# Score products of a vision tower, issued by stationary width instead of by group

## The diff under test

The twenty-four products of `score` are the same, with the same operands and destinations; their order is another. Before, a group issued all its products: far 2, near 2, far 1, near 1, far 0, near 0. After, far 2 (width 80) of all four groups is issued first, then near 2 and far 1 (34 and 48) of all, then near 1, far 0 and near 0 (32, 16, 32) of all. The two signals to VectorE stand behind the last product of groups 1 and 3, as before.

```diff
                 for g in range(GROUPS):
-                    dst = bank[6 + g // 2][:, (g % 2) * 2 * GT:(g % 2 + 1) * 2 * GT].rearrange(
-                        "p (h t) -> p h t", h=2)
-                    for j in reversed(range(SPANS)):
-                        k0, n = SPAN_T * j, SPAN_TOKENS[j]
-
-                        n_far = n if j else SPAN_T // 2
-                        pe.matmul(dst[0:FAR_KEYS[j], :, k0:k0 + n_far], k_far[j][:, g, :],
-                                  q_dec[:, :, g * GT + k0:g * GT + k0 + n_far], start=True, stop=True)
-
-                        mm = pe.matmul(dst[k0:k0 + n, :, k0 + SPAN_T // 2:k0 + n], k_near[:, g, k0:k0 + n],
-                                       near_queries(slice(0, P), slice(0, 2), j)[:, :, g, :], start=True, stop=True)
+                    far(g, 2)
+                for g in range(GROUPS):
+                    near(g, 2)
+                    far(g, 1)
+                for g in range(GROUPS):
+                    near(g, 1)
+                    far(g, 0)
+                    mm = near(g, 0)
                     if g % 2:
                         mm.then_inc(s_scores, 1)
```

More of the change, by code:

```diff
@@ L516, in score, with far, near @@
                 pe.wait_ge(s_masked, 2 * it + 2)
-                for g in range(GROUPS):
-                    dst = bank[6 + g // 2][:, (g % 2) * 2 * GT:(g % 2 + 1) * 2 * GT].rearrange(
-                        "p (h t) -> p h t", h=2)
-                    for j in reversed(range(SPANS)):
-                        k0, n = SPAN_T * j, SPAN_TOKENS[j]
-                        n_far = n if j else SPAN_T // 2
-                        pe.matmul(dst[0:FAR_KEYS[j], :, k0:k0 + n_far], k_far[j][:, g, :],
-                                  q_dec[:, :, g * GT + k0:g * GT + k0 + n_far], start=True, stop=True)
-                        mm = pe.matmul(dst[k0:k0 + n, :, k0 + SPAN_T // 2:k0 + n], k_near[:, g, k0:k0 + n],
-                                       near_queries(slice(0, P), slice(0, 2), j)[:, :, g, :], start=True, stop=True)
+                dst = [bank[6 + g // 2][:, (g % 2) * 2 * GT:(g % 2 + 1) * 2 * GT].rearrange("p (h t) -> p h t", h=2)
+                       for g in range(GROUPS)]
+                def far(g, j):
+                    k0 = SPAN_T * j
+                    n_far = SPAN_TOKENS[j] if j else SPAN_T // 2
+                    return pe.matmul(dst[g][0:FAR_KEYS[j], :, k0:k0 + n_far], k_far[j][:, g, :],
+                                     q_dec[:, :, g * GT + k0:g * GT + k0 + n_far], start=True, stop=True)
+                def near(g, j):
+                    k0, n = SPAN_T * j, SPAN_TOKENS[j]
+                    return pe.matmul(dst[g][k0:k0 + n, :, k0 + SPAN_T // 2:k0 + n], k_near[:, g, k0:k0 + n],
+                                     near_queries(slice(0, P), slice(0, 2), j)[:, :, g, :], start=True, stop=True)
+                for g in range(GROUPS):
+                    far(g, 2)
[6 more added lines that the diff above has]
+                    mm = near(g, 0)
                     if g % 2:
```

## What the kernel has to compute

```python
def step(h, qkv):
    q, k, v = qkv
    h = alpha[None, :, :, None] * h + k[:, :, :, None] * v[:, :, None, :]
    o = jnp.einsum('bhi,bhij->bhj', q, h)
    return (h, o)
_, o = jax.lax.scan(step, h0, qkv_t)
o = jnp.moveaxis(o, 0, 1) * gate
```

## Baseline

| what | us |
|---|---|
| median of 3 runs (841.8 to 842.15) | 842.04 |
| span of the profiled execution | 839.9 |
| TensorE busy with matmuls | 813.4 (97%) |
| TensorE loading weights | 770.7 (92%) |
| VectorE busy | 510.4 (61%) |
| ScalarE busy | 290.2 (35%) |
| far products, L524, 768 instructions | 98.5 |
| near products, L527, 768 instructions | 71.4 |

### Its profile

The page is one execution under the profiler, slowest core; times in us unless marked ns, Lnnn a source line. Parts: engine busy times, 40 slices in busy tenths (PEclk is TensorE's granted clock), DMA queues, the critical chain, the costliest instruction groups (busy, mean ns, idle before and its releaser), DMA issues.

```text
span 839.9 us, 16812 instructions
## 1 busy us (share of the span) xinstructions
PE 813.4 (97%) x5960; PEld 770.7 (92%) x5960; DVE 510.4 (61%) x1279; ACT 290.2 (35%) x567; POOL 255.0 (30%) x228
## 2 busy tenths in 40 slices
PE   6869999999999999999899999999999999999998
PEld 6758888888888888898899999999999999999998
DVE  5875665666656667348955555555565555555554
ACT  5561121121121211486433333333333333333332
POOL 4650201202013200781532333233323323332332
PEclk9988999999999999999999999999999999999999
DMA  7300000000000200100122322322322233222222
GB/s 245 132 26 2 26 2 26 25 0 25 0 0 0 101 2 2 38 1 2 43 82 103 107 84 69 107 101 95 97 70 99 95 99 109 78 75 104 68 59 96
DMA packets 25908, 52.37 MB, mean 62 GB/s; under 512 B 3344, under 2 KB 20624, under 8 KB 25872
## 3 DMA queue, kind: packets, MB, share of 16 engines
q1 hardware_dynamic: 25872, 51.90, 19.0%
HBM read 50.08 MB, written 1.81 MB: 62 GB/s over the span
## 4 chain that ended last, share of the span: by engine, by line
PE 88%; DVE 7%; ACT 1%; POOL 1%; issue 1%; DMA 1%; SPq 0%; DVEq 0%; ACTq 0%
PE bank L424 24%; PE bank L425 23%; PE bank L426 23%; PE bank L524 6%; PE bank L527 5%; PE bank L539 3%; PE bank L510 2%; DVE moving_parts L746 1%; DMA gated_heads<-in_w_tok 1%; DVE gated_heads L856 1%; PE bank L457 1%; POOL xn_lo L1381 1%; PE bank L465 0%; DVE router L961 0%; DVE router L973 0%
## 5 line engine op out<-in xcount | busy, mean ns | idle before, releaser
L1472 POOL TENSOR_TENSOR gated_heads<-gated_heads 128x392 f32<-128x392 f32 x128 | 132.0, 1032 | 275.1 <-ACT gated_heads L1293 274.1
L1058 DVE TENSOR_TENSOR gated_heads<-bank,gated_heads 128x392 f32<-128x392 f32 x136 | 76.7, 566 | 165.8 <-POOL gated_heads L1472 144.6
L424 PE MATMUL bank<-xn_hi,weights_even 128*128 128x392 f32 x416 | 145.4, 350 | 3.9 <-DVE gated_heads L1058 2.6
L425 PE MATMUL bank<-xn_hi,weights_even 128*128 128x392 f32 x416 | 143.0, 344 | 0.0
L426 PE MATMUL bank<-xn_lo,weights_even 128*128 128x392 f32 x416 | 142.1, 342 | 0.0
L424 PE MATMUL bank<-xn_hi,weights_odd 128*128 128x392 f32 x384 | 132.7, 346 | 0.0
L425 PE MATMUL bank<-xn_hi,weights_odd 128*128 128x392 f32 x384 | 130.8, 341 | 0.0
L426 PE MATMUL bank<-xn_lo,weights_odd 128*128 128x392 f32 x384 | 130.1, 339 | 0.0
L1293 ACT ACTIVATE gated_heads<-bank 128x392 f32<-128x392 f32 x136 | 67.4, 499 | 166.8 <-PE bank L426 166.8
L1298 ACT ACTIVATE moving_parts<-gated_heads 128x392 fp32r<-128x392 f32 x136 | 71.6, 528 | 97.9 <-DVE gated_heads L1058 97.9
L524 PE MATMUL bank<-work 128*80 128x68 f32 (+2 forms) x768 | 98.5, 232 | 4.0 <-DVE bank L940 4.0
(11 more groups left out here) (147 smaller groups left out, 1422.9 us busy)
## 6 DMA issues: line engine op xcount, KB each, us to landing
gated_heads<-comb_dram SPq DMA_DIRECT2D x128, 196.0 KB, 3.3
weights_raw<-in_w_ffn SPq DMA_DIRECT2D x17, 768.0 KB, 5.6
weights_raw<-in_w_qkvg SPq DMA_DIRECT2D x8, 512.0 KB, 3.7
gated_heads<-in_patches SPq DMA_DIRECT2D x4, 588.0 KB, 6.8
gated_heads<-in_patches SPq DMA_DIRECT2D x4, 392.0 KB, 5.1
out_ch<-token_store SPq DMA_DIRECT2D x4, 392.0 KB, 2.3
weights_raw<-in_w_o SPq DMA_DIRECT2D x2, 512.0 KB, 5.8
gated_heads<-in_patches SPq DMA_DIRECT2D x4, 196.0 KB, 3.8
```

Of the source, the lines that this page charges most:

```text
L424: pe.matmul(dst, wl, xh, start=first, stop=False)
L425: pe.matmul(dst, wh, xh, start=False, stop=False)
L1058: dve.tensor_tensor(hidden[e], bank[2 * e + 1][:, 0:BT], silu_g[e] if shared else weighted[e], ALU.mult).then_inc(s_hidden_done, 1)
L1472: pool.tensor_tensor(weighted[e], silu_g[e], comb[b % 2][:, e * BT:(e + 1) * BT], ALU.mult).then_inc(s_weighted_done, 1)
```

## On the chip

The kernel now needs 4.7% less time.

The kernel fell from 841.92 us (841.74 to 842.15, 4 runs) to 803.12 us (801.63 to 804.13, 4 runs): ratio 0.9534, 95% interval 0.952 to 0.9547, faster by 38.8 us. The span of the profiled execution went from 839.9 to 799.9 us.

The account below looks back on a forecast made before the run. TensorE's occupation was taken to bound the 32 attention iterations. Three of four groups losing 0.41 us gave 1.2 us an iteration, 39 us in all (842 - 39 = 803 us); with 3 us held back, 806 us, range 795 to 820.

Parts of the forecast that it names:

- TensorE's occupation is the time of this stage: In the 32 attention iterations TensorE runs without a gap, so its instructions set the time; four score groups take about 3 us.
- Nothing else takes over: Later masks do not delay the scores: VectorE sits idle 0.85 us after the second mask until the next key projection lands.
- the distance from the end of the query scaling to the scores does not change: VectorE's query scaling ends 0.27 us before the scores start; the projections set that distance, so it stays.
- If the excess belonged to each load or to the bank that is written, nothing would be saved (845 us): Rival for the scores: nothing saved, later masks add some 0.1 us an iteration, 845 us; within 0.2% 0.05, slower 0.02.
- 0.41 us of excess: Per score group, time beyond streaming, tied to width changes: 0.12, 0.15 and 0.14 us per part; three of four groups lose it.
- the two comparison runs: Equal-width runs giving streaming time: 16 instructions of 98 columns, 0.051 us each; four transposes of 128 columns, 0.12 each.
- The parts in a run of equal width: Scaled by columns, a score group's parts (80; 34 and 48; 32 and 16) need about 0.13, 0.10 and 0.10 us.
- the sum: Score groups: three of four lose 0.41 us, 1.2 us an iteration, 39 us in 32 iterations.
- the allowance: A little taken off the sum, 3 us, since products of 32 columns may be bound by issuing and not by columns.
- The array seems to run empty before a load of another width: Supposed mechanism in TensorE's scores: the array empties at each width change; such changes fall from twelve to three an iteration.

## Review

### Why the prediction was right

The main cause of the outcome is the number of times per iteration that TensorE goes from one class of stationary width to another: 80, then 34 or 48, then 32 or 16. Each costs about 0.13 us. The change cuts twelve to three, and the scores of a steady iteration went from 3.02 to 1.85 us; 38.8 us over 9 x 32 changes is 0.135 each. Orders with 10 and 6 changes took 833.6 and 816.3 us, on the line between 842 and 803; two orders with 9 took 831.0 and 827.7, where the line has 829. With the old order kept and the narrowest operands only widened to 34 columns, so that four changes fall away, the kernel took 829.7 us.

- *TensorE's occupation is the time of this stage.* Right. A whole steady iteration became 1.18 us shorter (8.81 to 7.63), as much as its scores did.
- *Nothing else takes over; the distance from the end of the query scaling to the scores does not change.* Right. VectorE ends that scaling 0.26 to 0.46 us before the scores need it from the third iteration on, in both kernels, and its idle time behind the later masks shrank from 0.85 to 0.48 us without being used up.
- *If the excess belonged to each load or to the bank that is written, nothing would be saved (845 us).* It belongs to neither: the changed kernel makes the same loads into the same banks and took 803 us, and the kernel with the old order and widened operands, which keeps the order of the banks too, gained 12.6 us.
- *A group carries 0.41 us of excess that comes with the change of width.* Right in size: 38.8 / (3 x 32) = 0.40 us for each group freed of it, 1.18 / 3 = 0.39 in a steady iteration. The reading held because the two comparison runs, sixteen small products at 0.051 us and four transposes at 0.12, were of one width each. The first was not quite free of the excess: inside it the products start 0.042 us apart, and the rest of its 0.82 us is its entry and its step out to the class of the transposes. "Width" was said too loosely: 34 with 48, and 32 with 16, alternate freely. Counted strictly, the width changes 24 times an iteration before and 18 times after; that only twelve count and three stay was taken for granted without a reason, and it held.
- *The parts in a run of equal width need 0.13, 0.10 and 0.10 us a group.* A little low. In the changed kernel the part of 34 and 48 took 0.59 us for four groups and ends in one change of class. With that taken off at 0.12 us (0.15 against 0.03 on the chain of waits that ended last), it comes to (0.59 - 0.12) / 4 = 0.12 us a group, the part of 32 and 16 to the same, and the part of 80 to 0.13. The kernel before was under-read by nearly as much: its first group, which the sum used, comes behind transposes of the class of width 80 and took 0.74 us, while the later ones took 0.77. The two errors cancel, and the first iteration, which the sum did not treat apart, gave 1.4 us beyond a steady one. So it is in part luck that the sum without the allowance, 842 - 39 = 803 us, was on the mark and the 3 us held back for narrow products were not needed.
- *The array seems to run empty before a load of another width.* The price was tested, this mechanism was not isolated. The weight loads of the changed kernel (PEld, one iteration) agree with it:

```profile
198.59 0.39 PEld L510 LDWEIGHTS bank<-identity,work 128*98 128x98 f32 x4
198.96 0.69 PEld L523 LDWEIGHTS bank<-work 128*80 128x80 f32 x8
199.72 0.11 PEld L528 LDWEIGHTS bank<-work 128*34 128x34 f32 x1
```

From width 98 to 80, the loads start at 198.96 us, 0.11 ahead of their first matmul at 199.07. Into width 34, the load starts at 199.72, 0.07 us after the last load of width 80 ended and at the very time of its own matmul: it was not let in ahead. The row of weight loads also stands idle ahead of the first load of a class. The sums, with that idle time in the last column, are for the kernel before from 70 to 335 us (30 iterations) and for the changed one from 70 to 305 us (31):

```profile
L524 PEld LDWEIGHTS bank<-work 128*80 128x80 f32 x240 | 27.0, 148 | 4.1
L527 PEld LDWEIGHTS bank<-work 128*34 128x34 f32 x240 | 17.0, 110 | 8.5
L527 PEld LDWEIGHTS bank<-work 128*32 128x32 f32 x480 | 22.9, 109 | 9.4
...
L523 PEld LDWEIGHTS bank<-work 128*80 128x80 f32 x240 | 20.4, 151 | 0.4
L528 PEld LDWEIGHTS bank<-work 128*34 128x34 f32 x248 | 10.6, 112 | 2.2
L528 PEld LDWEIGHTS bank<-work 128*32 128x32 f32 x496 | 17.2, 110 | 2.4
```

It fell from 22.0 to 5.0 us, from 0.73 to 0.16 us an iteration: 0.064 us a change, about half of the price. How much of the 0.13 us is emptying and how much the load that no longer overlaps, no run separates.

The Trainium skill says in "TensorEngine Tiling (Array Packing)", section "Tiling Modes", that "Mode switching requires drain": the array can be split into column tiles of 128, 64 or 32, and changing the split, not merely the tile, empties it. The three classes of this kernel, 80, then 34 and 48, then 32 and 16, fall into those three splits, and the trace agrees: a step between classes shows a piece of 0.14 to 0.15 us on the chain of waits, a step between widths of one class 0.03 or less.

### What to carry to other kernels

Where short products of several stationary widths are issued, count the changes of class in the order of issue, not the products, and order by class across independent groups as far as data and PSUM allow. The price is of this case: about 0.13 us a change. The busy share will not point there: TensorE showed 97% both before and after, with no idle time ahead of the narrow products. The sign is a piece of 0.14 to 0.15 us at one product on the chain of waits where its neighbours take 0.03, and idle time of the weight loads at the same place (0.73 us an iteration before, 0.16 after). A run of one width elsewhere in the same trace says what the work needs.

### What the hardware showed that was not expected

Products of two column positions start out of program order. In the changed kernel each group's products of width 34 are issued ahead of those of its width 48, group after group, so that only the last two instructions of width 48 come behind all of width 34; but in the timeline of PE all eight instructions of width 34 had started by about 199.98 us, when the last four of width 48 (from 199.99 us on) were still to come. The two write different partitions (64 to 97, and 0 to 47), and each seems to proceed at its own pace, the one with 36 columns ahead of the one with 64. The same section of the Trainium skill says that different tiles execute loads and matmuls in parallel; the trace agrees, with starts 0.01 us apart at 199.72 and 199.73.
